# Gate products as rows in one PSUM bank, a scan over 128 chunk rows with carried ends, and the low part of x on VectorE

**Profile.** One profiled execution on the slowest core, in us unless ns is written; L12 is line 12 of the kernel. 1 busy time (PEld: TensorE's weight loads), 2 busy tenths in 40 slices (PEclk: granted clock), 3 DMA queues, 4 the chain that ended last, 5 costly groups with the idle time before them and its releaser, 6 DMA issues.

```text
span 946.4 us, 16904 instructions
## 1 busy us (share of the span) xinstructions
PE 855.6 (90%) x5353; PEld 683.9 (72%) x5353; DVE 674.6 (71%) x1731; ACT 352.0 (37%) x620; POOL 406.9 (43%) x387
## 2 busy tenths in 40 slices
PE   6998996569999999999999999999999999999966
PEld 5887884547777777777777767777777777777745
DVE  6767665356777777787777777787777787868654
ACT  3756535223333333334242424242424242433221
POOL 6224350845262636363536262636353535443200
PEclk8978966668999999999999999999999999999979
DMA  4734322420040304040404030313122131300000
GB/s 110 197 120 153 135 89 90 136 89 24 1 122 0 122 0 122 0 122 0 122 0 122 11 111 16 106 41 81 60 61 79 43 93 29 105 17 23 1 12 11
DMA packets 50537, 65.68 MB, mean 69 GB/s; under 512 B 9664, under 2 KB 35928, under 8 KB 48472
## 3 DMA queue, kind: packets, MB, share of 16 engines
q1 hardware_dynamic: 50520, 65.47, 23.2%
HBM read 48.42 MB, written 17.04 MB: 69 GB/s over the span
## 4 chain that ended last, share of the span: by engine, by line
PE 50%; issue 14%; DVE 14%; DMA 9%; POOL 8%; ACT 3%; SPq 2%; POOLq 1%; DVEq 0%; ACTq 0%
PE bank L1344 12%; DMA max_b<-max_scratch 8%; PE bank L1314 5%; PE bank L1318 5%; PE bank L1315 5%; PE bank L1334 3%; PE bank L1287 3%; DVE st L935 3%; POOL x_lo L487 3%; PE bank L1263 2%; PE bank L1131 2%; DVE Y L947 2%; DVE out_sb L947 2%; PE bank L1261 2%; PE bank L1268 1%
## 5 line engine op out<-in xcount | busy, mean ns | idle before, releaser
L752 ACT ACTIVATE s_in<-bank 128x512 f32<-128x512 f32 x144 | 86.1, 598 | 197.3 <-PE bank L1318 196.3
L546 POOL TENSOR_TENSOR rs<-ve,half 128x4 f32<-128x4 f32 x32 | 32.6, 1020 | 269.7 <-DVE ve L943 269.7
L1344 PE MATMUL bank<-ewout,h 128*128 128x128 f32 x1024 | 146.5, 286 | 0.0
L1344 PEld LDWEIGHTS bank<-ewout,h 128*128 128x128 f32 x1024 | 123.9, 191 | 25.3 <-issue 25.3
L1047 DVE TENSOR_TENSOR h<-s_in,bank 128x512 f32<-128x512 f32 x144 | 98.1, 682 | 57.2 <-PE bank L1318 51.5
L1314 PE MATMUL bank<-yT_hi,in_hi 128*128 128x512 f32 x288 | 128.9, 448 | 5.8 <-DVE h L1047 5.8
L1315 PE MATMUL bank<-yT_hi,in_lo 128*128 128x512 f32 x288 | 115.4, 401 | 0.0
L1318 PE MATMUL bank<-yT_lo,in_hi 128*128 128x512 f32 x288 | 115.4, 401 | 0.0
L1051 DVE TENSOR_TENSOR h<-h,bank 128x512 f32<-128x512 f32 x128 | 87.2, 682 | 19.8 <-PE bank L1334 19.8
L532 POOL TENSOR_TENSOR D<-a_tok,max_b 128x512 f32<-128x512 f32 x64 | 65.4, 1043 | 74.6 <-DMA max_b<-max_scratch 73.7
L897 DVE TENSOR_TENSOR state<-kept,bank 64x130 f32<-64x130 f32 x128 | 36.6, 286 | 66.9 <-POOL kept L561 39.7
(11 more groups left out here) (185 smaller groups left out, 1749.2 us busy)
## 6 DMA issues: line engine op xcount, KB each, us to landing
max_b<-max_scratch SPq DMA_DIRECT2D x16, 1024.0 KB, 7.8
xact_scratch<-xact SPq DMA_DIRECT2D x16, 512.0 KB, 3.0
xa<-xact_scratch SPq DMA_DIRECT2D x16, 512.0 KB, 6.6
inter_w<-inter_scratch SPq DMA_DIRECT2D x32, 256.0 KB, 7.1
x_in<-in_L_attn_x_dram SPq DMA_DIRECT2D x16, 256.0 KB, 3.5
xt_scratch<-x_t SPq DMA_DIRECT2D x16, 256.0 KB, 3.4
xT<-xt_scratch SPq DMA_DIRECT2D x16, 256.0 KB, 8.1
x_res<-in_L_attn_x_dram SPq DMA_DIRECT2D x16, 256.0 KB, 3.0
```

The costliest lines, as they stand in the source:

```text
L752: act.activation(s_in[:, j % 2], bank[4][:], ACT.Silu).then_inc(silu_done, 1)
L1344: i = pe.matmul(bank[7][:, k * P:(k + 1) * P], h2[:, j % 2, k * P:(k + 1) * P], w, start=(j == k == 0), stop=(j == NJ), skip_group_check=True)
```

**Timings so far.**

| what | value |
|---|---|
| time, median of 3 runs | 957.55 us (948.77, 957.55, 957.84) |
| span of the profiled execution | 946.4 us |
| busy: PE / DVE / ACT / POOL | 90% / 71% / 37% / 43% of the span |
| 101 to 114 us (one batch row of phase one): PE 11.50, DVE 10.43, ACT 8.57, POOL 5.80 us busy | granted TensorE clock 1.00 |
| 88 to 101 us: PE 13.00, DVE 7.54, ACT 6.50, POOL 1.78 us busy | clock 0.61 |
| 128 to 142 us (end of the gate products): PE 14.00, DVE 8.70, ACT 2.65, POOL 4.84 us busy | clock 0.50 |
| 142 to 158 us (the scan): PE 12.02, DVE 10.13, ACT 9.31, POOL 0.13 us busy | clock 0.63 |

**Computes.**

```python
x_mlstm, z = split(x @ W_up)                    # 2 x 256 columns
x_act = swish(conv4(x_mlstm))                   # four taps along the sequence
q, k = headwise(x_act, Wq), headwise(x_act, Wk)
v = headwise(x_mlstm, Wv)
ig = concat([q, k, v]) @ W_ig + b_ig            # 4 heads
fg = concat([q, k, v]) @ W_fg + b_fg
log_f = log_sigmoid(fg)
lfc = cumsum(log_f)                             # along the 1024 positions
logD = where(tril, lfc - lfc.T + ig.T, -inf)    # per batch row and head
mD = max(logD, axis=-1)
C = q @ k.T * 64 ** -0.5 * exp(logD - mD)
norm = maximum(abs(C.sum(-1)), exp(-mD))
h = (C / (norm + 1e-6)) @ v
x = layernorm(x + ((headnorm(h) * norm_w + skip * x_act) * swish(z)) @ W_down)
x = layernorm(x + moe(x))                       # 16 experts, the best 4 per token, and a shared one
```

**Patch.** The gate products are turned round. The weights are the stationary operand, padded with zeros to 32 columns (g_pad), so that the 4 columns of batch row b stand at its rows; the activations stream, 128 positions at a time. Chunk k of 128 positions writes partitions 32k to 32k+31, that is its own column tile, and all batch rows, both gates and both halves add into bank 5. The copies to SBUF and the transposes after the last batch row are gone. There are 24 products of 128 streamed columns for each half and batch row, where there were 12 products of 8 streamed columns. TensorE's loop over the batch rows is unrolled.

The scan works on 128 rows (chunk k of the half, batch row, head) x 2 halves x 128 positions. Its local chunk ends are moved by small products to 32 rows, an 8 step scan carries them, and they go back the same way; the running maximum is then a maximum with the carried end. ScalarE's table is loaded ahead of the scan. Only the rows of the first half are stored before the first loads of the mixer; the rows of the second follow. The low part of x is taken on VectorE, between the first and the second tap.

```diff
-        b_i = sb("b_i", [R, 1])
-        b_f = sb("b_f", [R, 1])
+        b_i = sb("b_i", [P, 1])
+        b_f = sb("b_f", [P, 1])
...
-        g_act = sb("g_act", [P, NP, 2 * NH])
-        g_x = sb("g_x", [P, 2 * NH])
+        g_pad = sb("g_pad", [P, NP + 1, 2, 2 * R - NH])
...
-        gates = sb1("gates", [P, CS, 2, R])
...
+        min_f = sb1("min_f", [P, HALVES, P])
...
-            half_of = lambda t: t.rearrange("(b f) h t -> f b h t", f=HALVES)
+            def store_rows(dram, rows, s, f):
+                by_chunk = dram.rearrange("(b f) h (k t) -> f k b h t", f=HALVES, k=NC)
+                for k in range(NC):
+                    sp.dma_start(by_chunk[f, k], rows[k * R:(k + 1) * R, f]).then_inc(s, 16)
+
             sp.wait_ge(dve_scan, SCAN_MAX)
-            for f in range(HALVES):
-                sp.dma_start(half_of(max_d)[f], run_max[:, f * G:(f + 1) * G]).then_inc(max_stored, 16)
-            sp.wait_ge(max_stored, 16 * HALVES)
+            store_rows(max_d, run_max, max_stored, 0)
+            sp.wait_ge(max_stored, 16 * NC)
             load_max(0)
             sp.wait_ge(act_scan, SCAN_INTER)
-            for f in range(HALVES):
-                sp.dma_start(half_of(inter_d)[f], rows_inter[:, f * G:(f + 1) * G]).then_inc(rows_stored, 16)
+            store_rows(inter_d, rows_inter, rows_stored, 0)
             sp.dma_start(decay_d.rearrange("h b c -> b h c"), rows_decay[:]).then_inc(rows_stored, 16)
-            sp.wait_ge(rows_stored, 16 * (HALVES + 1))
-            sp.wait_ge(dve_scan, DVE_SCAN)
+            sp.wait_ge(rows_stored, 16 * (NC + 1))
             load_inter(0)
             for par in range(2):
...
+            store_rows(max_d, run_max, max_stored, 1)
+            store_rows(inter_d, rows_inter, rows_stored, 1)
+            sp.wait_ge(max_stored, 16 * HALVES * NC)
+            sp.wait_ge(rows_stored, 16 * (HALVES * NC + 1))
...
-            def x_low(b):
-
-                for f in range(HALVES):
-                    pool.wait_ge(xt_out[f], b + 1)
-                    pool.tensor_tensor(x_lo[:, f], x_t[:, f], x_hi[:, f].bitcast(F32), ALU.subtract
-                                       ).then_inc(x_lo_done[f], 1)
-
-            x_low(0)
 
...
@@ -626,6 +623,7 @@
                 act.wait_ge(xt_mm[f], b + 1)
                 if not (isinstance(b, int) and b == 0):
                     act.wait_ge(gate_x_mm[f], b)
+                    act.wait_ge(x_lo_done[f], b)
                     act.wait_ge(xt_stored[f], 16 * b)
                 copy(x_hi[:, f], bank[0][:])
                 copy(x_t[:, f], bank[0][:]).then_inc(xt_out[f], 1)
@@ -662,8 +660,6 @@
                         act.wait_ge(up_mm[f], b * 2 * NP + NP + p + 1)
                         act.activation(silu_z[:, p, bass.ds(b * S + f * G, G)], bank[3 + p][:], ACT.Silu
                                        ).then_inc(up_out[f], 1)
-                    if not first:
-                        phase1_gates(b - 1, f)
 
...
-                copy(g_act[:].rearrange("p s d -> p (s d)"), small[:, 0:n8])
...
-                copy(g_x[:], bank[7][:, INNER:INNER + 2 * NH]).then_inc(weights_ready, 1)
-
-            def phase1_gates(b, f):
-
-                act.wait_ge(gate_mm[f], b + 1)
-                dst = gates[:, f * NC:(f + 1) * NC].rearrange("p k t r -> p (k t) r")[:, :, bass.ds(b * NH, NH)]
-                copy(dst, bank[5 + f][:, 0:NC * 2 * NH].rearrange("p (k h) -> p k h", h=NH)).then_inc(gate_out[f], 1)
-
+                copy(g_pad[:, NP, :, R - NH:R],
+                     bank[7][:, INNER:INNER + 2 * NH].rearrange("p (t h) -> p t h", t=2)).then_inc(weights_ready, 1)
 
...
-                act.activation(abs_f[:, c * 512:(c + 1) * 512], bank[2 + c][0:R, :], ACT.Abs, bias=b_f[:]).then_inc(act_scan, 1)
+            act.preload_act_table_set("natural_log_exp_and_others")
+
+
+            for f in range(HALVES):
+                act.wait_ge(gate_mm[f], B)
+            act.activation(abs_f[:].rearrange("p f t -> p (f t)"), bank[5][:, HALVES * P:], ACT.Abs,
+                           bias=b_f[:]).then_inc(act_scan, 1)
+            act.wait_ge(act_scan, 1)
+            act.activation(exp_f[:], abs_f[:], ACT.Exp, scale=-1.0).then_inc(act_scan, 1)
             act.wait_ge(act_scan, 2)
-            act.activation(exp_f[:], abs_f[:], ACT.Exp, scale=-1.0).then_inc(act_scan, 1)
-            act.wait_ge(act_scan, 3)
             act.activation(log_f[:], exp_f[:], ACT.Ln, bias=1.0).then_inc(act_scan, 1)
+            act.wait_ge(ends_mm, 1)
+            copy(end_rows[:].rearrange("r k t f -> r (k t f)"), bank[7][0:R, 0:NC * 2 * HALVES]).then_inc(act_scan, 1)
             mix_front(0)
-            for n, rows in ((9, rows_inter), (10, rows_decay), (11, rows_w)):
-                act.wait_ge(dve_scan, n)
-                act.activation(rows[:], rows[:], ACT.Exp).then_inc(act_scan, 1)
-            act.wait_ge(dve_scan, 12)
+            act.wait_ge(dve_scan, SCAN_DECAY)
+            act.activation(rows_decay[:], rows_decay[:], ACT.Exp).then_inc(act_scan, 1)
+            act.wait_ge(dve_scan, SCAN_MAX)
+            for f in range(HALVES):
+                act.activation(rows_inter[:, f], run_max[:, f], ACT.Exp, scale=-1.0, bias=carry[:, f:f + 1]
+                               ).then_inc(act_scan, 1)
+            act.wait_ge(dve_scan, SCAN_MAX + 1)
+            for f in range(HALVES):
+                act.activation(rows_w[:, f], rows_a[:, f], ACT.Exp, bias=neg_end[:, f:f + 1]).then_inc(act_scan, 1)
+            act.wait_ge(dve_scan, DVE_SCAN)
             act.activation(rows_floor[:], rows_floor[:], ACT.Exp, scale=-1.0).then_inc(act_scan, 1)
 
...
+            def x_low(b, f):
+                dve.wait_ge(xt_out[f], b + 1)
+                dve.tensor_tensor(x_lo[:, f], x_t[:, f], x_hi[:, f].bitcast(F32), ALU.subtract
+                                  ).then_inc(x_lo_done[f], 1)
+
             def phase1(b):
-                first = isinstance(b, int) and b == 0
+                first, last = isinstance(b, int) and b == 0, isinstance(b, int) and b == B - 1
                 for f in range(HALVES):
                     for t in range(TAPS):
+                        if t == 1:
+                            if f == 0:
+                                x_low(b, 1)
+                            elif not last:
+                                x_low(b + 1, 0)
...
+            x_low(0, 0)
             phase1(0)
-            with dve.Fori(1, B) as b:
+            with dve.Fori(1, B - 1) as b:
                 phase1(b)
-
-
-            for c in range(2):
...
+
+
+            for f in range(HALVES):
+                dve.wait_ge(gate_mm[f], B)
+            dve.wait_ge(act_scan, 1)
+            flat_rows = lambda t: t[:].rearrange("p f t -> p (f t)")
+            dve.tensor_scalar(flat_rows(min_f), bank[5][:, HALVES * P:], b_f[:], 0.0, ALU.add, ALU.min
+                              ).then_inc(dve_scan, 1)
+            dve.tensor_scalar(flat_rows(pre_i), bank[5][:, 0:HALVES * P], b_i[:], None, ALU.add).then_inc(dve_scan, 1)
+            dve.memset(carry_rows[:, 0:1], NEG)
+            dve.wait_ge(dve_scan, 2)
+            dve.wait_ge(act_scan, 3)
+            for f in range(HALVES):
+                i = dve.tensor_tensor_scan(lfc[:, f], min_f[:, f], log_f[:, f], 0.0, ALU.add, ALU.subtract)
+            i.then_inc(dve_scan, 1)
+            dve.wait_ge(dve_scan, 3)
+            dve.tensor_tensor(flat_rows(rows_a), flat_rows(pre_i), flat_rows(lfc), ALU.subtract).then_inc(dve_scan, 1)
             dve.wait_ge(dve_scan, 4)
+            for f in range(HALVES):
+                i = dve.tensor_tensor_scan(own_max[:, f], rows_a[:, f], rows_a[:, f], -3e38, ALU.max, ALU.max)
...
+            dve.tensor_copy(ends[:, 1], lfc[:, :, P - 1])
+            dve.wait_ge(dve_scan, 5)
+            dve.tensor_copy(ends[:, 0], own_max[:, :, P - 1]).then_inc(dve_scan, 1)
+
             dve.wait_ge(act_scan, 4)
...
-            dve.memset(before[:, 0:1], NEG)
+            by_chunk = end_rows[:].rearrange("r k t f -> r t f k")
+            for f in range(HALVES):
+                if f:
+                    dve.wait_ge(dve_scan, 6 + f)
+                dve.tensor_tensor_scan(carry_rows[:, f * NC + 1:(f + 1) * NC + 1], by_chunk[:, 0, f], by_chunk[:, 1, f],
+                                       carry_rows[:, f * NC:f * NC + 1], ALU.max, ALU.add).then_inc(dve_scan, 1)
+            dve.wait_ge(dve_scan, 8)
+            as_chunks = lambda t: t.rearrange("r (f k) -> r f k", f=HALVES)
+            dve.tensor_tensor(as_chunks(end_max[:]), as_chunks(carry_rows[:, 0:CS]), by_chunk[:, 0], ALU.max
+                              ).then_inc(dve_scan, 1)
+            dve.wait_ge(dve_scan, 9)
+            dve.tensor_tensor(rows_decay[:], carry_rows[:, 0:CS], end_max[:], ALU.subtract).then_inc(dve_scan, 1)
+            dve.wait_ge(carry_mm, 1)
+            dve.tensor_copy(carry[:], bank[7][:, NC * 2 * HALVES:NC * 2 * HALVES + HALVES]).then_inc(dve_scan, 1)
+            dve.wait_ge(dve_scan, 11)
```

(187 more changed lines are left out.)

6 lines of the change are left out of this document (1 added, 5 removed).

**Predicted.** VectorE's taps and GpSimd's x_lo were taken to bound phase one, with TensorE nearly as full. Winning 6 to 8 us in the halves, 6 in the scan and perhaps 1 in the tail gave -14 us: 943 us, range 928 to 959.

**Outcome.** The kernel now needs 2.7% less time.

| | before | after |
|---|---|---|
| median of 4 runs on one chip | 954.53 us (948.77 to 957.84) | 926.25 us (923.29 to 932.63) |
| ratio | 1 | 0.9726, 95% interval 0.9679 to 0.9772 |
| span of the profiled execution | 946.4 us | 930.9 us |
| last gate product ends | 142.1 us | 117.7 us |
| first weighed queries of the mixer start | 170.4 us | 143.7 us |

The change made the kernel 2.7% faster, about 26 to 28 us, where 14 were forecast. The two profiled executions differ by 15.5 us only: the one after the change is the slowest of its four runs. Its second phase took 787.3 us, and the same kernel profiled again took 782.7. A kernel with the second phase of before took 782.5 in another execution. The second phase therefore spreads by some 10 us from one execution to the next, and the two stages ahead of it are compared at their marks.

What follows compares the result with a forecast made beforehand.

Steps and rivals of the forecast that it cites:

- VectorE's half: Phase one, VectorE per 512 positions with x_lo there: about 1.0 + 0.65 + 4.05 = 5.7 us, against 6.7.
- Overlap of the column tiles: Phase one, TensorE's gate records: if column tiles overlap as well, 48 records take 2 to 3 us a half.
- The failed step: what a half saves: Phase one: 6.0 to 6.3 us a half, winning 0.4 to 0.7 us in each of about 14, 6 to 8 us.
- The end of phase one: The gates' tail at the low clock: may give 1 us more.
- The scan: From the last gates to the stores of the inter rows: 18 us shrink to 11 to 13, 6 us won.
- The strongest counter-case: TensorE in phase one: without column-tile overlap, 48 records take 5.7 us, a half 9, the kernel about 980; slower, chance 0.10.
- The second phase unchanged: The stage after phase one and the scan: the change leaves its time as it was.

**Why the forecast had the direction right and half the size.**

The forecast was 943 us, 928 to 959. The median was 926.25 us, below the range, and the ratio to before 0.9726. The gain had the right sign and about twice the size. Some 3 us of the distance are the starting point: the forecast subtracted 14 us from 957.55, the median of three runs of the kernel before, and that of four was 954.53.

**The main cause.** In phase one, TensorE and VectorE had no slack against each other before the change, and now VectorE runs almost without a gap. Before, TensorE's half of 512 positions needed 5.85 us at the higher clock, read from the kernel before with x_lo moved to VectorE, where TensorE was the full engine. VectorE's needed 5.89 us beside GpSimd's x_lo, read from the kernel after with x_lo back on GpSimd. They took 6.88 us on average over 11 halves, as in five of the seven batch rows TensorE waited 1.5 to 1.9 us for x_lo and VectorE then 2.3 to 2.9 us for the next x W_up from TensorE. Two more halves took 10.3 and 10.8 us at the lower clock. After, TensorE needs about 5.14 us (from 88.44 to 93.58 us between the starts of two halves' gate records), VectorE 5.49, and a half takes 5.49. VectorE's waits for xm (the copied x W_up that its taps read) were 23.5 us between 29.8 and 130 us before, and none after; one wait of 0.67 us for x_t is left. The last gate product moved from 142.1 to 117.7 us: 24.4 us of the measured 26 to 28.

**Which part of the change does it.** Either of two parts alone gives most of it, so their gains don't add. Counted from the first tap of the second batch row to the last gate product, the stretch took 112.3 us before. With the turned gate products and the new scan but x_lo on GpSimd it took 90.0, with x_lo on VectorE alone 95.2, with both 86.4: gains of 22.3, 17.1 and 25.9 us. As times the first was 0.9786 of the kernel before and the second 0.985, with intervals that overlap. The turned products shorten TensorE's half, x_lo on VectorE shortens VectorE's and takes away the wait, and whichever comes first frees the other engine. Unrolling TensorE's loop alone did nothing (ratio 1.0006, 0.9965 to 1.0046). The turned products also took away ScalarE's copies of the gates; what these were worth was not measured apart.

**VectorE's half: nearly right.** The forecast had 5.7 us, 0.65 of it the subtraction. The subtraction took 0.68 us, and the half 5.49.

**Overlap of the column tiles: right, and larger.** From products in two row tiles, at 0.066 us a record, the forecast expected 2 to 3 us for the 48 gate records of a half (at that pitch they would take 3.2). Gate records took 0.65 us for 16 and 1.08 for 32, together 1.73 us, where the 24 old ones took 2.8. With the weights padded to 128 columns, the same 32 records took 3.73 us and the kernel 957.18 us in one run, about 31 us more than with column tiles. Without the tiles nothing would have been won: the kernel before took 949.19 us (941.30 to 954.26) on that chip. The Trainium skill's page "TensorE: Matmul & The Clock Gate", Part 3, gives 2.38 times for three column tiles of 512 streamed columns. The trace agrees in kind: 3.73 against 1.08 us is 3.5 times for four tiles of 128.

**The failed step: what a half saves.** The forecast took 6.7 us a half before, held 6.0 to 6.3 after, and so won 0.4 to 0.7 us in each of 14 halves, 6 to 8 us, "less where the clock is low". Over the 13 halves between the first tap of the second batch row and that of the last half, the mean was 7.44 us before and 6.06 after, 1.4 us a half and 17.9 us in all. Two sizes were wrong. At the higher clock a half came down to 5.49 us: the allowance above VectorE's half was not needed, as TensorE's stayed below it. And 6.7 us is a half of a good batch row before (13.46 us for the one that began at 113.09). The halves at the low clock took 10.3 and 10.8, so that there the gain was larger, not smaller. That the mean after lies within 6.0 to 6.3 is luck: twelve of the halves took 5.49 to 6.26 us, and one, beside a split on GpSimd, took 12.0. These windows of before (columns: window, length, busy us of PE, PEld, DVE, ACT, POOL, granted clock, DMA share, GB/s) show a fall:

```profile
84.00:86.00 2.00, 2.00 (x17) 1.66 (x16) 2.00 (x4) 1.43 (x4) 2.00 (x1) 1.00 0.41 160
86.00:88.00 2.00, 0.50 (x3) 0.36 (x3) 0.42 (x1) 0.00 (x0) 1.54 (x1) 1.00 0.97 301
88.00:90.00 2.00, 2.00 (x13) 1.87 (x11) 1.09 (x3) 1.20 (x2) 0.00 (x0) 0.74 0.17 64
90.00:94.00 4.00, 4.00 (x15) 3.42 (x14) 4.00 (x6) 3.30 (x7) 1.78 (x1) 0.50 0.18 68
```

TensorE stood idle for x_lo, and then its clock went from 1.00 (2.4 GHz) to 0.50 (1.2 GHz), and the next half took 10.3 us. With TensorE's slack the low clock cost little. After the change these windows, in the same columns, have it:

```profile
58.00:66.00 8.00, 4.45 (x23) 2.92 (x24) 8.00 (x14) 4.69 (x10) 0.11 (x1) 0.50 0.40 131
66.00:68.00 2.00, 2.00 (x19) 1.20 (x21) 2.00 (x4) 1.81 (x4) 0.00 (x0) 0.53 0.04 14
68.00:75.00 7.00, 7.00 (x100) 5.22 (x91) 6.33 (x11) 4.62 (x10) 0.00 (x0) 1.00 0.50 174
```

The two halves that began at 59.9 and 65.4 us took 5.49 us all the same, and the next one 6.26, with VectorE's wait of 0.67 us in it. With the old gate products and x_lo on VectorE, a half at the low clock took 8.60 us.

**The end of phase one: missed.** The forecast had 1 us. From the first tap of the last half to the last gate product 15.5 us passed before and 7.6 after. Before, 32 gate records at the low clock took 6.83 us ahead of the last ones, and VectorE's last taps lay beside GpSimd's split of the expert weights into a high and a low part, where two tap instructions took 3.81 us in place of 1.0. With x_lo off GpSimd the split runs earlier, in the middle of phase one, where one half took 12.0 us in place of 5.5:

```profile
49.38 10.60 DVE L821 SCALAR_TENSOR_TENSOR acc<-xm,vecs,acc 128x512 f32<-128x512 f32 x6
52.00 6.11 POOL L514 TENSOR_TENSOR in_lo<-in_w,in_hi 128x1152 fp32r<-128x1152 f32 x2
```

The split's own cost was moved, not removed.

**The scan: 6 us forecast, 2.4 measured.** From the last gate product to the first weighed queries, the mixer's queries times the scan's inter rows, 28.3 us passed before and 25.9 after. VectorE had the chunk ends 3.8 us behind the last gate product, but TensorE's program has the first key products ahead of those that carry the ends, and they waited for xa, loaded from DRAM, and ended 8.5 us behind it. With the key products moved behind the carry, the stretch was 21.8 us, 6.5 less than before, where 6 was forecast. So the estimate of the work was about right, and the wait in TensorE's order was overlooked.

**The sum at the first weighed queries.** They started 26.7 us earlier: 17.9 us from the 13 halves, 7.9 from the end of phase one and 2.4 from the scan, less 1.5 us by which the first tap of the second batch row came later in that profile. The forecast had 6 to 8, 1 and 6.

**The strongest counter-case: half right.** It put the kernel without overlap of the column tiles at 980 us with a half of 9 us. It was 957 us in one run, with TensorE's half at 8.57 us: 0.112 us a record in place of 0.12. Its clock stayed at 1.00 from 30 to 150 us, while in the kernel before, from whose 6.7 us a half the loss was counted, it fell three times.

**The second phase unchanged:** nothing is shown against it. From the first weighed queries to the end the executions spread from 774 to 787 us over all the kernels, before and after alike.

**What to carry to other kernels.**

Where two engines in a loop each need nearly the whole period, and wait for each other once in it, the period is longer than either's need: here 6.88 us from needs of 5.85 and 5.89. Taking 0.7 us from one of them then wins 1 us or more a pass, and here it also ended idle stretches of TensorE that its clock fell behind, so size such a change by the mean period of the whole stage, low-clock passes included, and not by a good one. Two cures of the same wait don't add. And before counting what a shorter chain of small steps wins, look at what stands ahead of it in the order of each engine it passes through.

**What the hardware showed that was not expected.**

- TensorE's clock held while its work did, with one exception. With the gate weights padded to 128 columns it was busy for 30 us in each of four 30 us windows, at 1.00 throughout. Before the change the clock fell three times between 30 and 142 us, each time in or some 1.3 us behind a wait for x_lo (1.48, 1.50 and 1.88 us, the products behind them from 48.83, 87.60 and 125.16 us on), and after the change at 57 us, in a stop of 6.20 us beside the split on GpSimd. Not each wait was followed by a fall: those up to 74.12 and 111.70 us before, of 1.51 and 1.50 us, were not. The exception is the old kernel with x_lo on VectorE: its clock fell at 121 us in a wait of only 0.43 us, behind 40 gate records of 8 columns in a row. Why these and not others is not shown. The Trainium skill's page "TensorE: Matmul & The Clock Gate", Part 1, has the clock throttled by default and released by activity; these windows agree in direction.
- Products of 32 stationary columns and 128 streamed ones in four column tiles follow each other at 0.026 us a record (32 in 1.08 us, the last of them 0.27), 4.3 times as fast as over the whole array.
- GpSimd's subtraction of 128 x 512 and VectorE's taps held each other up, one way or the other. Before, it took 4.26 us from 107.38 us on and ended 1.1 us behind six taps that took their 4.05 us. In the other half it took 1.54 us from 101.55 us on, and the six taps beside it took 5.08. The Trainium skill's page "SBUF — State Buffer", Summary: rules for kernel authors, says that where VectorE has two SBUF inputs and GpSimd reads SBUF, the second to issue blocks fully until the first is done. The rows agree, with a loss of 1.03 us on one side or a wait to the other's end; at 107.38 us GpSimd's one instruction came through only behind the whole chain of six taps.
